# Self-attention of a perceiver layer: four changes of order in the instruction streams of TensorE, ScalarE and VectorE

**Trace summary.** One profiled execution on the slowest core, in us unless ns is written; L12 is line 12 of the kernel. 1 busy time (PEld: TensorE's weight loads), 2 busy tenths in 40 slices (PEclk: granted clock), 3 DMA queues, 4 the chain that ended last, 5 costly groups with the idle time before them and its releaser, 6 DMA issues. The chain is left out here.

```text
span 693.9 us, 17212 instructions
## 1 busy us (share of the span) xinstructions
PE 644.2 (93%) x6566; PEld 502.8 (72%) x6566; DVE 402.3 (58%) x1498; ACT 409.7 (59%) x568; POOL 234.6 (34%) x209
## 2 busy tenths in 40 slices
PE   7889899999999999999999999999997888999997
PEld 4556677776777777677777767777665576889997
DVE  6575576757567675756767575576815674411212
ACT  3557666575766657576665757666564865353350
POOL 6356525333352533335253333542052240011110
PEclk9899999999999999999999999999999999999999
DMA  7966455656645564764555566535502000010111
GB/s 163 226 134 148 112 130 136 156 139 143 150 113 129 136 146 113 176 152 108 134 136 143 146 141 148 117 88 132 151 7 64 1 1 16 16 46 31 34 41 31
DMA packets 61539, 75.21 MB, mean 108 GB/s; under 512 B 9448, under 2 KB 45536, under 8 KB 61440
## 3 DMA queue, kind: packets, MB, share of 16 engines
q1 hardware_dynamic: 59074, 72.09, 43.5%
q10 hardware_dynamic: 2366, 1.71, 1.1%
HBM read 33.59 MB, written 0.52 MB: 49 GB/s over the span
## 5 line engine op out<-in xcount | busy, mean ns | idle before, releaser
L898 DVE CUSTOM_DVE_ANT_0 masked_scores_junk<-scores_rows,mark_pass 128x512 bf16<-128x512 f32 (+1 forms) x512 | 266.9, 572 | 152.0 <-PE scores_rows L653 150.4
L487 ACT ACTIVATE probs<-wide 128x1024 f32<-128x1024 f32 (+1 forms) x208 | 212.3, 1023 | 147.5 <-PE wide L669 145.0
L653 PE MATMUL scores_rows<-key_stack,q_pass 96*128 96x512 f32 (+1 forms) x512 | 163.8, 406 | 4.7 <-DVE chunk_max L898 2.7
L669 PE MATMUL wide<-q_pass,key_stack 98*128 98x256 f32 (+1 forms) x832 | 140.4, 294 | 18.7 <-DVE keys_lo L879 14.4
L669 PEld LDWEIGHTS wide<-q_pass,key_stack 98*128 98x128 f32 (+1 forms) x832 | 115.7, 185 | 48.7 <-issue 43.6
L375 POOL TENSOR_SCALAR mark_pass<-mask_raw 128x1601 bf16<-128x1601 int32 x15 | 84.3, 5621 | 185.0 <-DMA mask_raw<-in_mask_BxSxS_if 146.0
L702 PE MATMUL out_acc<-probs,values 128*32 128x128 f32 (+1 forms) x3328 | 115.2, 276 | 0.7 <-issue 0.3
L366 POOL TENSOR_TENSOR q_pass<-q_roles,constants 96x256 fp32r<-96x256 f32 x128 | 75.2, 616 | 91.3 <-PE wide L669 85.0
L702 PEld LDWEIGHTS out_acc<-probs,values 128*32 128x32 f32 (+1 forms) x3328 | 84.1, 109 | 29.7 <-issue 25.5
L653 PEld LDWEIGHTS scores_rows<-key_stack,q_pass 96*128 96x128 f32 x512 | 80.6, 191 | 32.1 <-DVE chunk_max L898 18.3
L1597 ACT ACTIVATE hidden<-moe_bank,b_cols 128x512 f32<-128x512 f32 x64 | 41.3, 689 | 49.9 <-PE moe_bank L1645 48.7
(11 more groups left out here) (222 smaller groups left out, 589.6 us busy)
## 6 DMA issues: line engine op xcount, KB each, us to landing
key_stack<-keys_hi SPq DMA_DIRECT2D x120, 128.0 KB, 2.4
mask_raw<-in_mask_BxSxS_if SPq DMA_DIRECT2D x32, 400.2 KB, 6.3
key_stack<-keys_hi SPq DMA_DIRECT2D x124, 72.1 KB, 2.1
context<-in_ctx SPq DMA_DIRECT2D x15, 512.0 KB, 4.6
key_stack<-keys_lo SPq DMA_DIRECT2D x60, 128.0 KB, 2.4
key_stack<-keys_lo SPq DMA_DIRECT2D x64, 72.1 KB, 2.1
w<-in_L_ffn_w SPq DMA_DIRECT2D x16, 256.0 KB, 3.0
context<-in_ctx SPq DMA_DIRECT2D x15, 256.0 KB
```

The lines of the kernel that those rows point to most:

```text
L487: nc.scalar.activation(probs[0:r, n % 3, :], bank(use)[0:r, :], ACT.Exp).then_inc(read_of(use), 1)
L653: last = nc.tensor.matmul(s1[n % 3][:, w * i:w * i + w], q1[b % 2][0:KS, P * j:P * j + P], kst[b % 2][0:KS, j // 2, 512 * c:512 * c + w], ...
L669: last = nc.tensor.matmul(s2[0:r, 256 * g:256 * g + 256], kst[b % 2][p0:p1, g, P * t:P * t + r], q2[b % 2][p0:p1, 256 * g:256 * g + 256], ...
L898: op = nc.vector.tensor_tensor_reduce(out=sjunk[:, n % 3, at:at + w], in0=s1[n % 3][:, at:at + w], in1=a1[b % 2][:, 512 * c:512 * c + w], ...
```

**Old kernel.**

| what | value |
|---|---|
| time, median of 3 runs | 696.44 us (696.32 to 698.14) |
| the profiled execution: its own time / its span | 695.93 us / 693.9 us |
| PE busy, of the span | 644.2 us (93%) |
| PEld, DVE, ACT, POOL busy | 502.8, 402.3, 409.7, 234.6 us |
| mean granted TensorE clock, share of full speed | 0.989 |

**Reference program.**

```python
x = x + _L0_xattn_ref(_layernorm(x), ctx_1024, ctx_1024, mask, ...)   # cross-attention, 16 heads of 8
x = x + _L0_attn_ref(_layernorm(x), Wq, Wk, Wv, Wo, rel_bias)        # self-attention: the change acts here
x = x + _L0_ffn_ref(_layernorm(x), router_w, router_b, w1, b1, w2, b2)  # 8 experts, the best 2 of each token

def _L0_attn_ref(hidden_states, Wq, Wk, Wv, Wo, rel_bias):
    ...
    gq = q.reshape(B, G, KV_HEADS, N, D_HEAD)
    gk = k.reshape(B, G, KV_HEADS, N, D_HEAD).mean(axis=1)
    gv = v.reshape(B, G, KV_HEADS, N, D_HEAD).mean(axis=1)
    scores = jnp.einsum('bghnd,bhsd->bhns', gq, gk)
    ...
    scores = scores + gbias
    attn = jax.nn.softmax(scores.astype(jnp.float32), axis=-1).astype(scores.dtype)
    out = jnp.einsum('bhns,bhsd->bhnd', attn, gv)
    ...
    out = jnp.tile(out, (1, 1, G))
    return out @ Wo.T
```

**Patch.** No instruction is added or taken away; four groups of them change their place. TensorE turns the combined weights ahead of the fourth pair of outputs, and it turns and projects the first half's tokens ahead of the third pair's output projection. VectorE normalises the first half's tokens ahead of dividing the third pair. ScalarE copies the turned tokens, and then the first query projection, ahead of the third and the fourth `copy_back`. In the loop TensorE projects the second half's queries ahead of turning the probabilities of tile 0, and the first half of its keys ahead of turning those of tile 1; ScalarE copies those keys at the head of iteration 3, ahead of its exponentials, and no longer at the end.

```diff
--- before.py
+++ after.py
@@ -1164,11 +1164,11 @@
             copy_back(1)
             deviation(0)
             copy_weights()
-            copy_back(2)
             act.wait_ge(xnT_ready, 1)
             nc.scalar.activation(xnT[:, 0:512], ps[4][:, :], ACT.Copy).then_inc(xnT_copied, 1)
+            copy_back(2)
+            copy_projection(0, 0)
             copy_back(3)
-            copy_projection(0, 0)
             copy_projection(0, 1)
             copy_projection(0, 2)
             deviation(1)
@@ -1177,6 +1177,8 @@
             act.wait_ge(xnT_ready, 2)
             nc.scalar.activation(xnT[:, 512:1024], half_bank(3), ACT.Copy).then_inc(xnT_copied, 1)
             for n in range(NTT + 2):
+                if n == 3:
+                    copy_projection(1, 2)
                 if n < NTT:
                     act.wait_ge(max_ready, n + 1)
                     for h in range(KVH):
@@ -1190,8 +1192,6 @@
                     nc.scalar.activation(sq_warm[:, :], eps, ACT.Sqrt)
                 if n == 1:
                     copy_projection(1, 0)
-                if n == 3:
-                    copy_projection(1, 2)
             act.wait_ge(keep.var_ready, 1)
             nc.scalar.activation(keep.rstd[:, 0:NTT // 2], keep.mean_var[:, 0:NTT // 2, 1], ACT.Sqrt, bias=eps).then_inc(keep.std_ready, 1)
             act.wait_ge(keep.shift_ready, 1)
@@ -1284,12 +1284,12 @@
             project(0)
             project(1)
             turn(2)
+            turn_weights()
             turn(3)
-            turn_weights()
+            turn_tokens(0)
             turn_back(2)
+            project_tokens(0, 0)
             project(2)
-            turn_tokens(0)
-            project_tokens(0, 0)
             turn_back(3)
             project_tokens(0, 1)
             project(3)
@@ -1356,14 +1356,14 @@
                     project_values(n)
                 if n == 2:
                     project_tokens(1, 0)
+                    project_tokens(1, 1)
+                if n == 3:
+                    project_tokens(1, 2)
                 if 2 <= n < NTT + 2:
                     turn_probs(n - 2)
-                if n == 2:
-                    project_tokens(1, 1)
                 if 3 <= n < NTT + 3:
                     attend(n - 3)
                 if n == 3:
-                    project_tokens(1, 2)
                     project_tokens(1, 3)
                 if n >= 4:
                     project_out(n - 4)
@@ -1426,8 +1426,8 @@
             normalise(0)
             normalise(1)
             statistics(0)
+            norm(0)
             normalise(2)
-            norm(0)
             normalise(3)
             statistics(1)
             norm(1)
```

**Predicted.** Self-attention was taken as bound by a chain of waits between engines, none of them full. Gains of 0.95 and 2.4 us, 3.35 us together, off 696.44 us gave 693.1 us, range 691.2 to 695.6.

**Outcome.** The edit saved 0.72% of the run time.

The changed kernel takes 691.87 us (median of 18 runs, 688.23 to 693.1) against 696.08 us for the kernel before beside it (18 runs, 692.17 to 699.14). The ratio is 0.9928, 95% interval 0.9913 to 0.9944: faster by 0.56 to 0.87%. The forecast was 693.1 us in a range of 691.2 to 695.6. The median lies in that range. The forecast gain was 3.35 us, the ratio says 5.0 us.

The account below looks back on a forecast made before the run.

Parts of the forecast that it names:

- First term: Ahead of the loop: ScalarE copies the first queries in its 1.43 us idle time, so first scores come 0.95 us sooner.
- Second term: In the loop: TensorE loses the 1.32 us wait for the key copy and 1.0 us of one projection; with small gaps 2.4 us.
- Third step: From tile 4's scores on: the order is the old one, so both gains reach the end, 0.95 + 2.4 = 3.35 us.
- The step that failed: Experts' start: the 4.2 us at granted clock 0.59 may come out shorter or longer, which is most of the range.

**Why the forecast was right on the order and too small in the sum.**

**The main cause.** The kernel is faster because the order of the instructions removes two waits on the chain of self-attention. From self-attention's first matmul to the loop's first scores it took 15.26 us instead of 16.34, from there to the scores of tile 4 it took 13.35 us instead of 15.62, and the rest of the loop took 21.04 us both times. That is 3.35 us, with the granted clock at 1.00 in each of these stretches. Done alone, the part ahead of the loop took 1.10 us off, the loop's part alone 2.26 us; each left the other stretch as it was. A second trace of the changed kernel gave 15.24, 13.34 and 21.04 us.

**First term: the first scores come sooner, forecast 0.95 us. Right: 1.08 us.** ScalarE had waited 1.43 us for the fourth pair's quotients and then worked without a gap for 4 us to the last projection. With the tokens normalised ahead of the third pair's division, it copied the first queries in that waiting time.

**Second term: the key copy leaves the way of tile 4, forecast 2.4 us. Right: 2.27 us.** TensorE's wait of 1.32 us for ScalarE's copy of the keys was gone, and so were the 1.28 us that the exponentials of tile 3 waited. The forecast made the term up of that wait and of 1.0 us for a projection of queries moved into idle time. Its parts came out otherwise: with the keys alone moved and the queries left, the stretch took 13.80 us, so 1.82 us come from the keys and their copy, and 0.45 us from the queries on top. The forecast had traced the start of this wait back to the queries, which hold VectorE; that link is real, but once the copy stands ahead of the exponentials it matters little that they are late.

**Third step: both gains reach the end. Right.** Past tile 4's scores the order is old, and the stretch to the experts was 21.04 us in both traces. That the measured terms add up to the forecast 3.35 us to the hundredth is luck: one came out 0.13 us larger, the other 0.13 us smaller.

**The step that failed: TensorE's clock was put at zero in the sum and looked for at one place only.** TensorE entered the experts at a granted clock of 0.59 for 4.2 us in the trace of before. The forecast said that this might come out shorter or longer, kept it in the sum as it was, and left 1.9 us below the forecast for everything together. The gain by the ratio was 5.0 us, 1.65 us more than the order's 3.35. The runs showed a clock that differs between executions, and in more places than that one.

In the pair of traces, the stretch at the experts' start was absent after the change, and the experts took 113.51 us instead of 115.08: 1.57 us less. But cross-attention, with low stretches in the first 60 us of the span, took 1.32 us more. Over all traces, self-attention began at 523.33 and 523.37 us where the first 60 us had a granted clock of 1.00, and at 526.84 and 527.14 us where they had 0.89; the forecast didn't price that place at all.

Over whole executions, five of the changed kernel's 18 had a mean clock of 0.998 or more and took 688.23 to 688.74 us, the other thirteen 690.67 to 693.1 us. Of the 18 of before beside them, one came under 693 us; the clocks of these 18 aren't on record. Five later executions of before at 0.998 or more took 691.75 to 692.29 us. All six of the changed kernel that reached 0.998 have a mean of 688.39 us against 691.94 us: 3.55 us, close to the order's 3.35.

The mean times of before (42 executions) and of the changed kernel (27) differ by 4.35 us; at the same mean granted clock, with 4.3 us for each 1% of clock as a line through 109 executions has it, by 3.6 us (+-0.35). So the order is worth about what was forecast, and about 0.7 us of the 4.35 us is clock: 0.9931 against 0.9914. How much of the 1.65 us of the first comparison is clock stays open; its interval, 3.9 to 6.1 us, contains the 4.35 us.

**What stays open.** It isn't shown whether the changed order itself lets the clock fall less often. Twice the standard error of the difference between 0.9931 and 0.9914 is 0.0018, as large as the difference. Six matmuls whose results nobody reads, added to the waits of the old order, put the mean clock at 0.9941, against 0.9920 in the executions of before beside it, and left the old stretches as they were, but the ratio of 0.999 (0.9967 to 1.0012) shows no gain. Of the traces, four with the old order ahead of the loop (one of them with a matmul added at its very end) each had one low stretch past the first 60 us, and four with the new order or with work added all through that part had none. That grouping was made after the traces were seen.

**The base was a small sample too.** The 696.44 us of before were three executions. The medians of the kernel before in the three comparisons were 696.08, 695.8 and 695.09 us, with single executions from 691.75 to 699.14. The second comparison of the changed kernel with the kernel before gave a ratio of 0.9948 (0.9927 to 0.9969), or 3.6 us.

**What to carry to other kernels.**

Where several engines wait for each other and none is full, measure the time between a few marks that every order of the instructions has in common; here the stretches of self-attention repeated within 0.02 us at full clock while whole executions scattered by 7 us. Look for the instruction that stands behind a wait it doesn't need: the key copy behind late exponentials cost 1.8 us, and moving it in its engine's list cost nothing in the stretches behind it. If stretches of low clock are in the trace of before, at its start too, price the case that they are absent and put that case into the range, and compare executions at the same mean clock before a small difference is credited to the change.

**What the runs showed of the hardware.**

Past the first 60 us, a low stretch of TensorE's clock was in four of eight traces, about 3 to 4 us long and 1.2 to 1.6 us dear, and not in one place: at the experts' start (before, and with the keys alone), ahead of the loop (with three added matmuls), and at 601 us (the loop's part alone). The last is the surprise. These are TensorE's rows ahead of it:

```profile
591.61 7.31 PE L1656 MATMUL moe_bank<-w,hidden 128*128 128x128 f32 x64
598.85 1.15 PE L1674 MATMUL moe_bank<-b,gates_T 8*128 8x128 f32 x8
599.85 1.05 PE L1674 MATMUL turn_bank<-b,gates_T 8*128 8x128 f32 x8
600.83 0.50 PE L1641 MATMUL moe_bank<-x_normed_T_hi,w_lo 128*128 128x512 f32 x1
...
601.44 0.63 PE L1645 MATMUL moe_bank<-x_normed_T_lo,w_hi 128*128 128x512 f32 x1
```

No wait stands ahead of the fall: 7.3 us of full matmuls and 2 us of matmuls of 8 rows, back to back. In the other direction, the changed kernel waited the same 1.39 us ahead of the experts as the kernel before and kept its clock in both traces. In the rows a 512-column matmul takes 0.63 us in such a stretch and 0.39 us outside it; a granted clock of 0.50 is the 1.2 GHz level, 1.00 the 2.4 GHz level.

The Trainium skill, TensorE: Matmul & The Clock Gate, in Part 1 (The HAM clock gate), says that this gate has two states alone, at these two levels, and that the same kernel gets a different number of slow matmuls from one run to the next. The windows and the scatter here agree: a window wholly inside a low stretch reads 0.50 (580 to 582 us in the trace of before). Single executions of the changed kernel had mean clocks from 0.989 to 1.0, and the five of the first 18 at 0.998 or more took 688.23 to 688.74 us. The Trainium skill advises on the same page (Why this matters for your kernels) to avoid idle gaps of TensorE between bursts. The trace with the fall at 601 us has no gap ahead of it.
